# ScalarE's order in the last three scanning half steps: the states' high part ahead of the second activation

## The chip, the cores and the metric

The kernel runs on one core of a Trainium2 chip. The metric is device time in microseconds (us), the median of several executions. The engines are TensorE (PE, with weight loads shown as PEld), VectorE (DVE), ScalarE (ACT), GpSimd (POOL) and SyncE (SP, which issues DMAs). Each engine works through its own queue in order; semaphores release one engine's instructions after another's.

## The reference, cut to what matters

The input x has 4 sequences of 2048 tokens and 512 channels. Two diagonal complex state-space layers with 128 states run over it, one forward and one backward in time; then come a normalisation, a product with a ternary-quantised 512x512 weight, and a second normalisation:

```python
Lambda_bar = jnp.exp(Lam * Delta)
Bu = x @ B_bar.T                                   # complex
_, xs = associative_scan(_bin_op, (La, Bu), axis=1) # state recurrence over time
ys = jnp.real(xs @ C_tilde.T) + D * x
y = gelu(ys)                                       # exact gelu, per direction
x = layernorm(x + y_fwd + flip(y_bwd))
x = layernorm(x + x @ (ternary(weight) * scale).T)
```

## The kernel before, in words

Each sequence is cut into 4 chunks of 512 tokens, so there are 32 pairs of chunk and direction. The work goes in half steps, numbered q, whose order is planned at the top of the file. Of a chunk, TensorE makes the input product (`u_products`, into PSUM `pu` or `pf`). VectorE turns it by a rotation that makes the recurrence real (`rotate_in`), runs two scans (`scan`, L1175) and turns the result back (`turn_out`, L1183 and L1184; `states_out`, L1194 and L1195) into `st`. For accuracy each factor of a product is split into a rounded high part and a low part. ScalarE makes the high part of the states, `st_hi` (`states_high`, L646), and keeps the chunk's last state in `carry` (L649); GpSimd makes the low part `st_lo` (`states_low`, L959).

The output product of scan n (`y_products`) is done in two halves e = 0 and 1 of 256 channels, both in the same two PSUM banks `py`. Of each half, ScalarE first puts D * x into the banks (`seeds`, two instructions, L680); TensorE adds `ct_hi` by `st_hi` (L463), `ct_lo` by `st_hi` (L465), and then `ct_hi` by `st_lo` (L473); ScalarE takes the sum out with `gelu` (L705). So seeds(n + 1, 0) wait for gelu(n, 1), and `py` is free for the next chunk only then. TensorE raises `hi_used` when the last L465 of half 1 is done, four matmuls (L473) ahead of `y_done`, which releases gelu(n, 1).

When both directions of a chunk are summed (`add`, GpSimd, L998), the chunk is fed forward in two pairs of 128-token tiles. ScalarE scales the sum (`scaled`, L718, tile `r`) and makes its high part `s_hi` (`high`, L726); GpSimd makes the low part `s_lo` (`sum_low`, L983). TensorE transposes `r` into a PSUM bank (L495) and adds the high-part (L508) and low-part (L513) products with the ternary weight `wc` (`feed_forward`). VectorE gathers statistics (`sum_stats`, L1226; `tile_stats`, L1239), GpSimd makes the factors (`norm_factors`, L966 and L968), ScalarE writes `res` (`final`, L755), SyncE stores it.

The half steps that the change touches are q = 32, 33 and 34, in the loop at L837 on ScalarE. No input product is left in them; each has one scan, one output product (n = q - 4) and one pair of tiles. The loop's last turn, q = 35, has an output product but no scan. In half step q ScalarE makes the states of scan n + 1, the seeds of its first half, the high part of the next pair's sum, and a copy of the next scan's input into PSUM (`waiting_input`, L662), for which VectorE's scan of the next half step waits (`put_back`). `states_high(n)` has two waits and then its two instructions:

```python
if n:
    act.wait_ge(hi_used, n)
act.wait_ge(st_ready, n + 1)
nc.scalar.activation(st_hi[:, :, :], st[:, :, :], ACT.Copy).then_inc(st_hi_ready, 1)
```

`st_ready` comes from VectorE's L1195. TensorE's order in such a half step is y_products(n, 0), feed_forward of the pair's first tile, y_products(n, 1), feed_forward of the second tile, transposes of the next pair. VectorE's is sum_stats, scan, turn_out, states_out, two tile_stats, variance. GpSimd's is add(n, 0), states_low(n + 1), sum_low of the next pair, norm_factors, add(n, 1). In the main loop before (q from 10 to 30) ScalarE already has states_high ahead of the second `gelu`.

Of the kernel before, what the change touches and what calls it, by code (L numbers as in the profile page):

```python
# [51 lines left out]
def opens(s):  # L52

    b, c, d = s
    return NUMBER[s] < NUMBER[(b, c, 1 - d)]
# [97 lines left out]
def build(nc, x_d, bt_d, ct_d, wt_d, d_d, par_d, out_d):  # L153
# [5 lines left out]
    with ctx:  # L159
# [120 lines left out]
        def scan_of(q):  # L280
            return HALVES[q].scan if 0 <= q < len(HALVES) else None
# [300 lines left out]
        def _(act):  # L582
# [59 lines left out]
            def states_high(n):  # L642
# [4 lines that stand above are left out]
                b, _, d = SCANNED[n]  # L647
                edge = T - 1 if d == F_ else 0
                nc.scalar.activation(carry[:, d, b % 2, :], st[:, :, edge], ACT.Copy).then_inc(carried, 1)  # L649

            def waiting_input(q):

                s = HALVES[q].scan

                if q < LEAD:

                    act.wait_ge(rotated, MADE_AT[s] + 1)
                    act.wait_ge(wc_ready, HB)
                else:
                    act.wait_ge(rotated, min(max(MADE_AT[s] + 1, q), NV))  # L660
                    act.wait_ge(st_ready, NUMBER[s])
                nc.scalar.activation(banks(scan_banks(q))[:, ::-1, :], v[:, V_SLOT[s], :, :], ACT.Copy)\  # L662
                  .then_inc(put_back, 1)
# [19 lines left out]
            def seeds(n, e):  # L683
                seed(n, 2 * e)
                seed(n, 2 * e + 1)

            def gelu(n, e):
                s = SCANNED[n]
                key = s[0:2]
                if opens(s):  # L690
                    before = G_BEFORE[key]
                    if e == 0 and before is not None:

                        act.wait_ge(s_lo_ready, 2 * FEED_OF[before] + 2)
                        act.wait_ge(r_ready, 2 * FEED_OF[before] + 2)
                    elif e == 0 and G_SLOT[key] == 4:

                        act.wait_ge(ternary_ready, 1)
                    dst = g[:, G_SLOT[key], 2 * e:2 * e + 2, :]
                else:  # L700
                    if SECOND[s]:
                        act.wait_ge(added, 2 * (SECOND[s] - 1) + e + 1)
                    dst = g2[:, e, :, :]
                act.wait_ge(y_done, 2 * n + e + 1)
                nc.scalar.activation(dst, py[:, :, :], ACT.Gelu).then_inc(gelu_ready, 1)  # L705

            def summed(pair):
                f, e = divmod(pair, 2)
                key = FEEDS[f][0:2]
                act.wait_ge(added, 2 * SECOND[SECOND_OF[key]] + 2)  # L710
                return g[:, G_SLOT[key], :, W * e:W * e + W]

            def scaled(pair):
                if pair == 0:
                    act.wait_ge(scale_ready, 1)
                elif pair >= 2:
                    act.wait_ge(t_done, 2 * pair - 2)
                nc.scalar.activation(r[:, pair % 2, :, :], summed(pair), ACT.Identity, scale=inv_scale[:, 0:1]).then_inc(r_ready, 1)  # L718

            def high(pair):  # L720
                if pair >= 2:
                    act.wait_ge(ff_done, 2 * (pair - 1))
                else:

                    act.wait_ge(u_done, 2 * SECOND_HOME[-1] + 2)
                nc.scalar.activation(s_hi[:, pair % 2, :, :], summed(pair), ACT.Copy).then_inc(s_hi_ready, 1)  # L726
# [22 lines left out]
            def final(pair):  # L749
                act.wait_ge(shift_ready, pair + 1)  # L750
                for k in range(1 if pair == PAIRS[END] else 2):
                    tile = 2 * pair + k
                    if tile >= TB:
                        act.wait_ge(stored[tile % TB], 16 * (tile // TB))
                    nc.scalar.activation(res[:, tile % TB, :], feed_bank(pf, pu, pair, k), ACT.Identity,  # L755
                                         bias=shift[:, k:k + 1], scale=rstd[:, k:k + 1]).then_inc(final_ready, 1)
# [25 lines left out]
            for q in range(LEAD):  # L782
                n = Y_OF.get(q)
# [27 lines left out]
            for q in range(LEAD, TAIL_AT + 1):  # L811
                n = Y_OF[q]
# [24 lines left out]
            for q in range(TAIL_AT + 1, ALONE):  # L837
                n = Y_OF[q]
                if q == ALONE - 1:
                    high(PAIRS[ALONE])  # L840
                gelu(n, 0)
                seeds(n, 1)
                final(PAIRS[q - 1])
                scaled(PAIRS[q + 1])
                gelu(n, 1)
                if scan_of(q):
                    states_high(n + 1)
                    seeds(n + 1, 0)
                if q < ALONE - 1:
                    high(PAIRS[q + 1])  # L850
                if scan_of(q + 1):
                    waiting_input(q + 1)
# [497 lines left out]
```

## Time and profile before

| | us |
|---|---|
| median of 3 runs | 521.14 |
| lowest, highest | 520.52, 521.17 |
| the profiled execution: its time | 520.43 |
| the profiled execution: span of the core | 518.6 |
| granted TensorE clock (mean, share of full) | 0.998 |

The span runs from the first to the last instruction in the trace. In the page's table of engines, "busy" is the time in which at least one instruction of the engine is recorded, its share of the span in brackets, and the count of instructions behind it. In a list in order of time, a row has the start (us from the span's start), the duration, the engine, the line of the kernel, the operation, the tiles written and read, and in square brackets how long the engine sat idle before it and what released it. The chain of work that ended last is followed back from the last instruction; "issue" there is time in which nothing the profile shows was waited for.

### The profile page before, as it was taken

What the parts mean: (1) busy time and instruction counts of PE and PEld (TensorE: products, weight loads), DVE (VectorE), ACT (ScalarE), POOL (GpSimd) and SP (SyncE); (2) the same over time, 40 slices, a digit from 0 to 9 for tenths busy, and PEclk for the clock granted to TensorE, in tenths of its full rate; (3) what the DMA queues carried; (4) which work ended last, traced back from release to release, by engine and by line L of the source; (5) the groups of instructions that cost most, each with busy time, mean ns of one, the idle gap of its engine ahead of it and who ended that gap; (6) DMA issues with size and microseconds to landing.
All of it is one profiled execution on the core that took longest, in us unless ns stands there. A gap on an engine that the chain in (4) does not pass through costs nothing.

```text
span 518.6 us, 7147 instructions
## 1 busy us (share of the span) xinstructions
PE 506.7 (98%) x2322; PEld 413.0 (80%) x2322; DVE 412.7 (80%) x680; ACT 410.2 (79%) x669; POOL 383.1 (74%) x267
## 2 busy tenths in 40 slices
PE   8999999999999999999999999999999999999995
PEld 5588887878888888888888888888888887777784
DVE  8999999976794887983799577987579488887586
ACT  3766497698888888888879888898888878888873
POOL 7999367578767586868857787686876756699974
PEclk9999999999999999999999999999999999999999
DMA  8425989564458476384467836476445658541223
GB/s 285 201 83 162 217 197 250 161 150 162 162 130 233 125 203 204 134 216 118 142 164 218 228 123 174 125 216 175 164 162 121 149 137 244 125 160 42 83 112 132
DMA packets 24581, 85.41 MB, mean 165 GB/s; under 512 B 2912, under 2 KB 4192, under 8 KB 20448
## 3 DMA queue, kind: packets, MB, share of 16 engines
q1 hardware_dynamic: 19792, 68.04, 38.3%
q0 software_dynamic: 4608, 16.78, 17.9%
q8 instruction: 19, 0.31, 0.2%
q14 instruction: 18, 0.15, 0.1%
q10 hardware_dynamic: 144, 0.13, 0.1%
HBM read 68.16 MB, written 16.78 MB: 164 GB/s over the span
## 4 chain that ended last, share of the span: by engine, by line
PE 87%; ACT 4%; POOL 4%; issue 2%; DMA 1%; DVE 1%; SPq 0%; DVEq 0%; POOLq 0%; ACTq 0%
PE pu L437 19%; PE py L463 10%; PE py L465 10%; PE py L473 10%; PE pu L443 9%; PE pf L513 8%; PE pf L508 8%; PE pf L495 4%; PE pu L427 3%; POOL st_lo L959 2%; PE pu L513 2%; POOL s_lo L983 1%; PE pu L508 1%; PE pf L437 1%; ACT g L705 1%
## 5 line engine op out<-in xcount | busy, mean ns | idle before, releaser
L463 PE MATMUL py<-st_hi,ct_hi 128*128 128x512 f32 x256 | 102.5, 400 | 3.1 <-ACT py L680 3.0
L998 POOL TENSOR_TENSOR g<-g 128x1024 f32<-128x1024 f32 x32 | 76.7, 2401 | 33.7 <-ACT g L705 33.7
L465 PE MATMUL py<-st_hi,ct_lo 128*128 128x512 f32 x256 | 99.9, 390 | 0.0
L1145 DVE TENSOR_TENSOR prod<-pu,tab 128x1024 f32<-128x1024 f32 x30 | 36.7, 1223 | 69.8 <-PE pu L443 68.6
L983 POOL TENSOR_TENSOR s_lo<-g,s_hi 128x1024 fp32r<-128x1024 f32 x32 | 76.8, 2400 | 17.3 <-ACT s_hi L726 17.3
L959 POOL TENSOR_TENSOR st_lo<-st,st_hi 128x1024 fp32r<-128x1024 f32 x32 | 77.0, 2405 | 14.9 <-ACT st_hi L646 14.9
L680 ACT ACTIVATE py<-x_b,d_sb 128x512 f32<-128x512 f32 x124 | 80.8, 684 | 5.2 <-ACT g L705 0.4
L705 ACT ACTIVATE g<-py 128x1024 f32<-128x1024 f32 x64 | 65.0, 1016 | 21.5 <-PE py L473 21.5
L473 PE MATMUL py<-st_lo,ct_hi 128*128 128x512 f32 x256 | 68.7, 390 | 0.4 <-POOL st_lo L959 0.4
L947 POOL TENSOR_TENSOR x_lo<-x_a,x_hi 128x1024 fp32r<-128x1024 f32 x24 | 58.0, 2418 | 11.8 <-ACT x_hi L640 11.8
L437 PE MATMUL pu<-x_hi,bt_hi 128*128 128x512 f32 x200 | 61.8, 390 | 0.0
L437 PE MATMUL pu<-x_hi,bt_lo 128*128 128x512 f32 x200 | 61.6, 389 | 0.0
L463 PEld LDWEIGHTS py<-st_hi,ct_hi 128*128 128x128 f32 x256 | 48.1, 188 | 15.1 <-issue 5.6
L1175 DVE TENSOR_TENSOR_SCAN pu<-rho,carry,pu 128x512 f32<-128x512 f32 x44 | 54.1, 1276 | 4.4 <-ACT pu L662 4.0
L473 PEld LDWEIGHTS py<-st_lo,ct_hi 128*128 128x128 f32 x256 | 48.0, 188 | 11.0 <-POOL st_lo L959 0.8
L513 PE MATMUL pf<-wc,s_lo 128*128 128x512 f32 x208 | 55.9, 390 | 0.3
L508 PE MATMUL pf<-wc,s_hi 128*128 128x512 f32 x208 | 55.7, 390 | 0.0
L465 PEld LDWEIGHTS py<-st_hi,ct_lo 128*128 128x128 f32 x256 | 48.2, 188 | 9.0
L443 PE MATMUL pu<-x_lo,bt_hi 128*128 128x512 f32 x200 | 53.6, 390 | 0.0
L993 POOL DMA_DIRECT2D g<-x_dram x32 | 29.2, 911 | 27.1 <-ACT g L705 26.9
L646 ACT ACTIVATE st_hi<-st 128x1024 fp32r<-128x1024 f32 x32 | 33.7, 1054 | 19.1 <-DVE st L1195 10.6
L513 PEld LDWEIGHTS pf<-wc,s_lo 128*128 128x128 f32 x208 | 38.9, 188 | 9.1 <-POOL s_lo L983 1.1
(175 smaller groups left out, 1031.6 us busy)
## 6 DMA issues: line engine op xcount, KB each, us to landing
x_b<-x_dram SPq DMA_DIRECT2D x29, 1024.0 KB, 5.7
g<-x_dram POOLq DMA_DIRECT2D x32, 512.0 KB, 7.6
out_dram<-res SPq DMA_DIRECT2D x63, 256.0 KB, 2.0
x_a<-x_dram SPq DMA_DIRECT2D x28, 512.0 KB, 4.6
x_b<-x_dram SPq DMA_DIRECT2D x4, 512.0 KB, 7.3
g<-ct_dram SPq DMA_DIRECT2D x1, 1024.0 KB, 8.2
g<-wt_dram SPq DMA_DIRECT2D x1, 1024.0 KB, 11.0
x_a<-x_dram SPq DMA_DIRECT2D x1, 1024.0 KB, 8.7
```

The source lines that it names most:

```text
L437: nc.tensor.matmul(out[:, c, :], bt[:, h, 2 * d + c, :], hi[:, h, :], start=(h == 0 and bt is bt_hi), stop=False)
L443: mm = nc.tensor.matmul(out[:, c, :], bt_hi[:, h, 2 * d + c, :], lo[:, h, :], start=False, stop=(h == HB - 1))
L463: nc.tensor.matmul(py[:, k, :], ct_hi[:, 2 * d + c, P * h:P * h + P], st_hi[:, c, :], start=False, stop=False, skip_group_check=True)
L465: mm = nc.tensor.matmul(py[:, k, :], ct_lo[:, 2 * d + c, P * h:P * h + P], st_hi[:, c, :], start=False, stop=False, skip_group_check=True)
L473: mm = nc.tensor.matmul(py[:, k, :], ct_hi[:, 2 * d + c, P * h:P * h + P], st_lo[:, c, :], start=False, stop=(c == 1), skip_group_check=True)
L508: nc.tensor.matmul(bank, s_hi[:, pair % 2, h, P * k:P * k + P], wc[:, h, :], start=False, stop=False, skip_group_check=True)
L513: mm = nc.tensor.matmul(bank, s_lo[:, pair % 2, h, P * k:P * k + P], wc[:, h, :], start=False, stop=(h == HB - 1), skip_group_check=True)
L680: nc.scalar.activation(py[:, k, :], xb_of(n)[:, h, :], ACT.Identity, scale=d_sb[:, d, h:h + 1]).then_inc(seeded, 1)
L705: nc.scalar.activation(dst, py[:, :, :], ACT.Gelu).then_inc(gelu_ready, 1)
L959: nc.gpsimd.tensor_tensor(st_lo[:, :, :], st[:, :, :], st_hi[:, :, :].bitcast(f32), ALU.subtract).then_inc(st_lo_ready, 1)
L983: nc.gpsimd.tensor_tensor(s_lo[:, pair % 2, :, :], g[:, G_SLOT[FEEDS[f][0:2]], :, W * e:W * e + W], s_hi[:, pair % 2, :, :].bitcast(f32), ...
L998: nc.gpsimd.tensor_tensor(total, total, g2[:, e, :, :], ALU.add).then_inc(added, 1)
```

## The change

In the loop at L837, `states_high(n + 1)` goes from behind `gelu(n, 1)` to ahead of it. `seeds(n + 1, 0)` stay behind the `gelu`.

```diff
                 seeds(n, 1)
                 final(PAIRS[q - 1])
                 scaled(PAIRS[q + 1])
+                if scan_of(q):
+                    states_high(n + 1)
                 gelu(n, 1)
                 if scan_of(q):
-                    states_high(n + 1)
                     seeds(n + 1, 0)
                 if q < ALONE - 1:
                     high(PAIRS[q + 1])
```

## Rows read from the trace of the kernel before

**Rows 1.** The page's first part: busy time by engine.

```profile
PE 506.7 (98%) x2322; PEld 413.0 (80%) x2322; DVE 412.7 (80%) x680; ACT 410.2 (79%) x669; POOL 383.1 (74%) x267
```

**Rows 2.** The chain that ended last, 473 us to the end: start, us, what.

```profile
473.30 1.05 ACT st_hi L646
...
474.43 2.25 POOL st_lo L959
...
476.77 2.42 POOL s_lo L983
...
479.23 1.20 PE pf L513 x4
...
487.26 1.15 PE pu L508 x4
...
508.56 0.92 PE pu L513 x4
```

**Rows 3.** Who waited for whom, 449 to 485.1 us: total, times, longest.

```profile
PEld pf L513 <- POOL s_lo L983: 1.1, 2, 0.6
PEld pu L513 <- POOL s_lo L983: 0.6, 1, 0.6
```

**Rows 4.** ScalarE in order of time, half steps 32 to 35.

```profile
448.86 1.15 ACT L718 ACTIVATE r<-g,inv_scale 128x1024 f32<-128x1024 f32 x1
450.20 1.03 ACT L705 ACTIVATE g<-py 128x1024 f32<-128x1024 f32 x1 [0.19 <-PE py L473]
...
452.16 1.29 ACT L680 ACTIVATE py<-x_a,d_sb 128x512 f32<-128x512 f32 x2
...
461.45 1.00 ACT L705 ACTIVATE g<-py 128x1024 f32<-128x1024 f32 x1
...
463.39 1.29 ACT L680 ACTIVATE py<-x_b,d_sb 128x512 f32<-128x512 f32 x2
464.62 1.05 ACT L726 ACTIVATE s_hi<-g 128x1024 fp32r<-128x1024 f32 x1
...
472.38 1.03 ACT L705 ACTIVATE g<-py 128x1024 f32<-128x1024 f32 x1 [0.25 <-PE py L473]
...
474.34 1.29 ACT L680 ACTIVATE py<-x_b,d_sb 128x512 f32<-128x512 f32 x2
...
479.40 1.30 ACT L680 ACTIVATE py<-x_b,d_sb 128x512 f32<-128x512 f32 x2
```

**Rows 5.** VectorE's last states instruction, then ScalarE, in a main-loop half step.

```profile
423.83 0.68 DVE L1195 TENSOR_TENSOR st<-prod,pu 128x512 f32<-128x512 f32 x1
...
424.61 1.06 ACT L646 ACTIVATE st_hi<-st 128x1024 fp32r<-128x1024 f32 x1 [1.98 <-DVE st L1195]
...
425.66 1.01 ACT L705 ACTIVATE g<-py 128x1024 f32<-128x1024 f32 x1
426.76 1.30 ACT L680 ACTIVATE py<-x_b,d_sb 128x512 f32<-128x512 f32 x2
```

**Rows 6.** TensorE in order of time: the first output matmul of three halves.

```profile
464.21 0.47 PE L463 MATMUL py<-st_hi,ct_hi 128*128 128x512 f32 x1 [0.48 <-ACT py L680]
...
475.17 0.47 PE L463 MATMUL py<-st_hi,ct_hi 128*128 128x512 f32 x1 [0.19 <-ACT py L680]
...
480.27 0.43 PE L463 MATMUL py<-st_hi,ct_hi 128*128 128x512 f32 x1
```

**Rows 7.** VectorE in order of time, half steps 32 to 34: states and scans.

```profile
449.14 0.68 DVE L1195 TENSOR_TENSOR st<-prod,pu 128x512 f32<-128x512 f32 x1
...
455.48 2.46 DVE L1175 TENSOR_TENSOR_SCAN pu<-rho,carry,pu 128x512 f32<-128x512 f32 x2 [0.32 <-ACT pu L662]
...
460.97 0.68 DVE L1195 TENSOR_TENSOR st<-prod,pu 128x512 f32<-128x512 f32 x1
...
466.70 2.46 DVE L1175 TENSOR_TENSOR_SCAN pu<-rho,carry,pu 128x512 f32<-128x512 f32 x2 [0.61 <-ACT pu L662]
...
472.20 0.68 DVE L1195 TENSOR_TENSOR st<-prod,pu 128x512 f32<-128x512 f32 x1
```

## The prediction

> **What bounds the kernel now.** I began with the page's busy times: TensorE (PE) is busy for 98% of the span [rows 1], so a change elsewhere counts only where it opens or closes a gap on PE. Then I read the chain of work that ended last, in the stretch of the three half steps concerned (32, 33 and 34, from 449 to 485 us) and behind it. There the chain leaves PE: in half step 34 it runs ScalarE's states' high part, GpSimd's low part of the states, GpSimd's low part of the sums, and only then PE's low-part matmuls of the feed forward [rows 2]. From 487.26 to the last group of four at 508.56 the chain is PE alone, so whatever these half steps gain or lose goes to the end at full size. The waits of this stretch show how PE loses time: its feed-forward matmuls of L513 wait for GpSimd's `s_lo` in 0.6 + 0.6 + 0.6 us (1.7 us in all) [rows 3], and `py` matmuls wait for ScalarE's seeds, 0.48 us in half step 33 and 0.19 in 34 [rows 6]. Then I read the time-ordered list of ScalarE [rows 4] and of VectorE (DVE) [rows 5, 7], because the moved instruction waits for DVE's states.
>
> **The change, part by part.** Nothing is added or removed; two ScalarE instructions (`st_hi`, then the tiny `carry`) go ahead of the second `gelu`, three times. What changes is who waits for what.
>
> *Length of ScalarE's block.* In the old order the seeds begin 1.96 us after the `gelu` begins (450.20 to 452.16, 472.38 to 474.34; 1.94 in half step 33) [rows 4]. In the new order the block is `st_hi`, `carry`, `gelu`, seeds. The main loop runs it so already: 424.61, then `gelu` 425.66, then seed 426.76 [rows 5], 2.15 us. The new order is 0.19 longer even if nothing waits, because the seed must now follow the end of the `gelu` directly. So, with G the start of the old `gelu` and H that of the new `st_hi`, the seeds move by H - G + 0.19.
>
> *When H can be.* `st_hi` needs TensorE's release of the old `st_hi` and DVE's second states instruction (L1195). The release is four matmuls, some 0.92 us as four of the same size take [rows 2], ahead of the event that starts the `gelu`, so it is not what comes last. DVE's is: where `st_hi` is known to have waited for it, it began 0.78 us after L1195 began (423.83 to 424.61) [rows 5].
>
> *Half step 32.* L1195 begins at 449.14 [rows 7], so H = 449.92. The instruction ahead on ScalarE (448.86, 1.15 us long, some 0.09 of it overlapped) ends then too [rows 4]. G was 450.20. The seeds come at 452.07 instead of 452.16: 0.09 us gained.
>
> *Half step 33, the loop.* Now follow what the seeds set going. ScalarE's `s_hi` begins 1.23 us after the seeds (463.39 to 464.62) [rows 4], then the copy of the waiting input; DVE's scan waits for that copy (0.32 and 0.61 us idle, released by `pu` L662) and begins 3.32 and 3.31 us after the seeds; L1195 begins 5.49 and 5.50 us behind the scan (455.48 to 460.97, 466.70 to 472.20) [rows 7]. In the old order this ended in a `st_hi` that found the states ready, since the `gelu` covered DVE. In the new order it is closed: seeds, 3.31 to the scan, 5.50 to L1195, 0.78 to H, 2.15 to the next seeds, together 11.74 us a pass. The old passes were 11.23 us (452.16 to 463.39) and 10.95 us (463.39 to 474.34) [rows 4]. So the seeds of half step 33 come at 452.07 + 11.74 = 463.81, 0.42 late. PE's `py` matmuls start 0.82 behind the seeds there (464.21) [rows 6], already waiting for them: they are late by the same.
>
> *Half step 34.* 463.81 + 11.74 = 475.55 against 474.34: 1.21 us late. Seen from ScalarE: H is 473.40, G was 472.38, and the `gelu` that could have run is held behind `st_hi`, as are the seeds, `s_hi` and the copy behind it on that engine. PE waited 0.19 us at 475.17 for the seeds, starting 0.83 behind them [rows 6], so PE starts at 476.38, 1.21 late.
>
> *GpSimd.* It gets `st_hi` about 1.2 us earlier in half step 32, but its next work, `s_lo`, needs `s_hi`, which comes behind the seeds; so what is late next is `s_hi`. Half step 34: `s_hi` at 475.55 + 1.23 = 476.78; 1.13 to GpSimd's start (an instruction of 1.05 us and a release, as 473.30 to 474.43) gives 477.91; 2.46 to PE's L513 (476.77 to 479.23) gives 480.37 [rows 2]. That is 1.14 late, and the next `py` matmuls, 1.04 behind (480.27), would begin at 481.41. Their own seeds are 1.21 late (479.40 to 480.61), plus 0.83: 481.44 [rows 4, 6]. The later counts: 1.17 us.
>
> *After that* no seed or state is left, and PE, DVE and GpSimd all follow from this point; none of it is hidden. **Sum: -0.09 + (11.74 - 11.23) + (11.74 - 10.95) = +1.21 at the seeds, +1.17 at PE's last such start.** The profiled execution took 520.43 us, 0.71 below the median, so 521.60 on its own scale; on the median of 521.14 it is 522.3 us.
>
> *Bounds.* No row shows a late `gelu` in this stretch. From below, if the new block were no longer than the old (1.96, not 2.15), each pass is 0.19 shorter and the sum is 1.17 - 3 x 0.19 = 0.6. From above, 0.1 more release on each of the three blocks gives 1.5. I keep the main loop's 2.15, since that row is the same four instructions in the new order.
>
> **The rivals.** *The gaps close (faster).* If the states were ready by 0.19 us ahead of G in each pass, `st_hi` would cost the seeds nothing, GpSimd would start `s_lo` earlier, and up to the 1.7 us of waits at L513 [rows 3] would go: 519.4 us. For it: the chain does run `st_hi`, `st_lo`, `s_lo` [rows 2], and half step 32 meets the condition (449.92 against 450.20). Against it: in the other two H lies after G even in the old times (460.97 + 0.78 = 461.75 against 461.45; 472.98 against 472.38), and `s_lo` is bound by `s_hi` as soon as `st_lo` is out of the way. The Trainium skill, Perfetto Trace Analysis, section Optimization Strategy, says to take the gaps of the engine one wants to fill, find what instruction releases them, and make that start sooner. By that rule the edit is right and the time would fall; the trace supports the gaps, yet shows that the engine which has to act sooner is then blocked itself.
>
> *The delay doesn't compound (same).* If DVE's scan of half step 34 were not held by ScalarE's late copy, L1195 would stay at 472.20, H at 472.98 and the seeds at 475.13: 0.79 late, 521.9 us, 0.15%. Against it stands DVE's wait of 0.61 us for just that copy [rows 7]. Apart from this, releases shorter by some 0.05 us in each of the three blocks would bring my own sum just below what can be told; that is counted with the forecast below.
>
> **How the numbers follow.** A measurement of this kernel tells about 0.2%, 1.04 us, from no change. My sum is 0.13 us above that, so much of the chance for "same" comes from my own forecast: 0.85 for the loop (0.58 beyond the bound, 0.27 within it), 0.07 for the delay that doesn't compound, all same, and 0.08 for closing gaps. That gives faster 0.08, same 0.34, slower 0.58. The forecast's own range is 0.6 to 1.5 above the median, with the spread of the runs shown (0.65) partly added: 521.4 to 523.0. Reaching toward the other cases, 520.8 to 523.0.
>
> **What would show it.** On ScalarE `st_hi` of half steps 33 and 34 should be preceded by idle time released by DVE's L1195, about 0.2 and 0.9 us, with the second `gelu` directly behind `carry` and no wait of its own; three seeds at about 452.1, 463.8 and 475.6; `py` L463 with waits for the seeds of about 1.0 us in both of these half steps; GpSimd's `st_lo` followed by idle time released by `s_hi`; and the stretch from 487 on unchanged in length. If the scan starts of DVE stay at 455.5 and 466.7, the loop is not what I say. If PE's L513 finds `s_lo` ready in all three half steps and the seeds don't move, the first rival is right.

## The result, and the profile after

The changed kernel takes **521.77 us** in the median of 17 runs, the kernel before 520.58 us in 17 runs beside it: 1.19 us longer, ratio 1.0020 with a 95% interval of 1.0014 to 1.0026 (the ratio is not the quotient of the two medians, which is 1.0023). The prediction's sum was +1.17 us. The spans of the two profiled executions differ by the same, 519.8 against 518.6 us. Lines of VectorE and GpSimd are one higher than before (L1196 is the old L1195).

First ScalarE in order of time, the rows that answer to [rows 4]:

```profile
446.37 1.30 ACT L680 ACTIVATE py<-x_b,d_sb 128x512 f32<-128x512 f32 x2
...
449.98 1.05 ACT L646 ACTIVATE st_hi<-st 128x1024 fp32r<-128x1024 f32 x1
450.94 0.19 ACT L649 ACTIVATE carry<-st 128x2 f32<-128x2 f32 x1
451.04 1.01 ACT L705 ACTIVATE g<-py 128x1024 f32<-128x1024 f32 x1
452.14 1.30 ACT L680 ACTIVATE py<-x_a,d_sb 128x512 f32<-128x512 f32 x2
...
461.74 1.06 ACT L646 ACTIVATE st_hi<-st 128x1024 fp32r<-128x1024 f32 x1 [0.29 <-DVE st L1196]
...
462.79 1.00 ACT L705 ACTIVATE g<-py 128x1024 f32<-128x1024 f32 x1
463.89 1.30 ACT L680 ACTIVATE py<-x_b,d_sb 128x512 f32<-128x512 f32 x2
...
473.49 1.06 ACT L646 ACTIVATE st_hi<-st 128x1024 fp32r<-128x1024 f32 x1 [0.82 <-DVE st L1196]
...
475.64 1.30 ACT L680 ACTIVATE py<-x_b,d_sb 128x512 f32<-128x512 f32 x2
...
484.59 1.03 ACT L705 ACTIVATE g<-py 128x1024 f32<-128x1024 f32 x1 [0.21 <-PE py L473]
```

What to see: in half step 32 the new `st_hi` follows its neighbour without a wait. In 33 and 34 there is a new idle time before it, released by VectorE's states, and in 34 no `gelu` runs in that time any more. The distances of the seeds are 463.89 - 452.14 = 11.75 us and 475.64 - 463.89 = 11.75 us, where they were 11.23 and 10.95.

VectorE in order of time and TensorE's list, the answers to [rows 7] and [rows 6]:

```profile
455.46 2.46 DVE L1176 TENSOR_TENSOR_SCAN pu<-rho,carry,pu 128x512 f32<-128x512 f32 x2 [0.24 <-ACT pu L662]
...
467.22 2.46 DVE L1176 TENSOR_TENSOR_SCAN pu<-rho,carry,pu 128x512 f32<-128x512 f32 x2 [1.17 <-ACT pu L662]
...
472.71 0.68 DVE L1196 TENSOR_TENSOR st<-prod,pu 128x512 f32<-128x512 f32 x1
```

```profile
464.73 0.47 PE L463 MATMUL py<-st_hi,ct_hi 128*128 128x512 f32 x1 [1.04 <-ACT py L680]
...
476.48 0.47 PE L463 MATMUL py<-st_hi,ct_hi 128*128 128x512 f32 x1 [1.02 <-ACT py L680]
...
481.50 0.47 PE L463 MATMUL py<-st_hi,ct_hi 128*128 128x512 f32 x1
```

The scan of half step 34 waits for ScalarE's copy 1.17 us instead of 0.61: the lateness of one half step's seeds comes round as the lateness of the next one's states. On TensorE the waits for the seeds in half steps 33 and 34, 0.48 and 0.19 us before, are now 1.04 and 1.02 us.

The chain of work that ended last (start, us, what) shows one turn of the loop, from one `st_hi` (461.74) to the next (473.49). Before, it ran here through GpSimd and TensorE [rows 2]:

```profile
461.74 0.07 ACT st_hi L646
...
462.70 0.19 ACT carry L649
462.89 0.92 ACT g L705
...
463.89 0.07 ACT py L680
...
465.19 0.98 ACT s_hi L726
466.18 0.92 ACT pu L662
...
467.22 2.47 DVE pu L1176 x2
...
472.80 0.61 DVE st L1196
...
473.49 1.07 ACT st_hi L646
...
474.63 2.35 POOL st_lo L960
476.98 0.99 issue
...
478.01 2.41 POOL s_lo L984
...
480.46 1.20 PE pf L513 x4
```

`st_hi`, `gelu`, seeds, high part of the sum, copy, scan, states, `st_hi`: a ring through two engines that the old order left open. The 0.99 us of "issue" between `st_lo` and `s_lo` is GpSimd, free, waiting for `s_hi`; the summary of who waited for whom (us in total, times, longest), over 449 to 486 us, names this wait:

```profile
POOL s_lo L984 <- ACT s_hi L726: 3.1, 3, 1.0
...
DVE pu L1176 <- ACT pu L662: 1.4, 2, 1.2
ACT st_hi L646 <- DVE st L1196: 1.1, 2, 0.8
PEld pf L513 <- POOL s_lo L984: 1.1, 2, 0.5
PEld pu L513 <- POOL s_lo L984: 0.5, 1, 0.5
```

So the aim of an earlier `st_lo` was met in two half steps and bought next to nothing. Counted from half step 32's first seeds, `st_lo` begins 1.21 us earlier in 32 and 0.67 in 33, but 0.13 later in 34, where `st_hi` itself is late. The waits of TensorE's weight loads (PEld) at L513 are 1.6 us in sum, where they were 1.7 [rows 3], because `s_lo` waits for `s_hi` in all three half steps.

### The profile page after: what moved, and what is told of

Its sections match the earlier page's. It is cut to its first block, busy times and chain, and to the rows that moved or that the text cites. A ratio compares the mean times of both kernels' runs of the same rounds, so it can differ in the third digit from the quotient of the medians.

```text
span 519.8 us, 7147 instructions
## 1 busy us (share of the span) xinstructions
PE 506.6 (97%) x2322; PEld 412.8 (79%) x2322; DVE 412.7 (79%) x680; ACT 410.6 (79%) x669; POOL 383.1 (74%) x267
## 4 chain that ended last, share of the span: by engine, by line
PE 85%; ACT 6%; DVE 3%; issue 3%; POOL 2%; DMA 1%; SPq 0%; DVEq 0%; POOLq 0%; ACTq 0%
PE pu L437 19%; PE py L463 10%; PE py L465 10%; PE py L473 10%; PE pu L443 9%; PE pf L513 8%; PE pf L508 8%; PE pf L495 4%; PE pu L427 3%; PE pu L508 1%; PE pu L513 1%; PE pf L437 1%; ACT g L705 1%; DMA x_b<-x_dram 1%; ACT py L680 1%
## 5 line engine op out<-in xcount | busy, mean ns | idle before, releaser
L513 PE MATMUL pf<-wc,s_lo 128*128 128x512 f32 x208 | 55.9, 390 | 0.2
L508 PE MATMUL pf<-wc,s_hi 128*128 128x512 f32 x208 | 55.7, 390 | 0.0
L513 PEld LDWEIGHTS pf<-wc,s_lo 128*128 128x128 f32 x208 | 38.9, 188 | 9.1 <-POOL s_lo L984 1.1
```

Of the source, the lines that this page charges most:

```text
L508: nc.tensor.matmul(bank, s_hi[:, pair % 2, h, P * k:P * k + P], wc[:, h, :], start=False, stop=False, skip_group_check=True)
L513: mm = nc.tensor.matmul(bank, s_lo[:, pair % 2, h, P * k:P * k + P], wc[:, h, :], start=False, stop=(h == HB - 1), skip_group_check=True)
```

## The experiments

The effects are about as large as the spread of the runs, so each kernel was both timed and measured in its trace, from the start of half step 32's first seeds (446.37 above) to the start of half step 35's second `gelu` (484.59 above). Before, the two marks are:

```profile
446.30 1.30 ACT L680 ACTIVATE py<-x_b,d_sb 128x512 f32<-128x512 f32 x2
...
483.34 1.03 ACT L705 ACTIVATE g<-py 128x1024 f32<-128x1024 f32 x1 [0.23 <-PE py L473]
```

That is 37.04 us; after, it is 38.22 us, 1.18 longer. Each stretch is read from one execution. In the runs by half step the theory is the loop; the rival is that the new block itself costs, whatever the states do. The later runs name their own rivals.

**The new order in one half step at a time.** The edit, for half step 32 (for 33 and 34 the number alone differs):

```diff
+                if q in (32,):
+                    states_high(n + 1)
                 gelu(n, 1)
                 if scan_of(q):
-                    states_high(n + 1)
+                    if q not in (32,):
+                        states_high(n + 1)
                     seeds(n + 1, 0)
```

Half step 32:

> The new order in half step 32 alone. Theory (the states are late only in 33 and 34, and there they close a loop through the seeds): here the states are ready 0.28 us before the old activation started, so st_hi doesn't wait; seeds 0.09 us earlier, s_lo 0.1 to 0.2 earlier, sum about -0.15 us, ratio about 0.9997. Rival (the new block of four instructions, with the second activation and s_hi later in it, is what costs, alike in each half step): +0.4 us, a third of the whole, ratio 1.0008.

Half step 33:

> The new order in half step 33 alone. Theory: H is 461.75 (states) against an activation at 461.45, seeds at 463.90 instead of 463.39; half step 34, in the old order, still starts its activation when TensorE is done, so the delay is carried but doesn't grow: seeds there 0.46 late, sum +0.46 us, ratio 1.0009; st_hi in 33 with some 0.3 us idle released by DVE, none in 34. Rival (same cost in each half step): +0.4 us. The two don't differ here; the run is for the sum with the next one.

Half step 34:

> The new order in half step 34 alone. Theory: H is 472.98 against an activation at 472.38, so the seeds of half step 34 come 0.79 us late; sum +0.75 us, ratio 1.0014, st_hi with about 0.45 to 0.5 us of idle released by DVE (the old idle for TensorE no longer shows). With the other two alone, -0.15 + 0.46 + 0.75 = 1.06, and the whole change should be 0.1 above that since half step 34's states come later behind 33's seeds. Rival (same cost in each half step): +0.4 us, ratio 1.0008.

| new order in | stretch, us | against before | median, us | ratio and interval |
|---|---|---|---|---|
| 32 | 446.63 to 483.43: 36.80 | -0.24 | 520.47 (before 520.95) | 0.9992 (0.9983 to 1.0001) |
| 33 | 446.73 to 484.22: 37.49 | +0.45 | 521.50 | 1.0009 (1.0000 to 1.0018) |
| 34 | 446.53 to 484.35: 37.82 | +0.78 | 521.46 | 1.0012 (1.0003 to 1.0021) |
| all three | 446.37 to 484.59: 38.22 | +1.18 | 521.77 (before 520.58) | 1.0020 (1.0014 to 1.0026) |

The same move gains in one place and loses in another, so it has no fixed price: the rival's equal thirds are out. The intervals of 32 and 34 don't overlap either; by itself the gain in 32 is not told from no change by the timing and rests on the trace. The traces give the theory's steps. ScalarE with the new order in half step 33 alone (L1198 here is the old L1195):

```profile
462.19 1.06 ACT L646 ACTIVATE st_hi<-st 128x1024 fp32r<-128x1024 f32 x1 [0.21 <-DVE st L1198]
...
473.29 1.03 ACT L705 ACTIVATE g<-py 128x1024 f32<-128x1024 f32 x1 [0.20 <-PE py L473]
474.21 1.05 ACT L646 ACTIVATE st_hi<-st 128x1024 fp32r<-128x1024 f32 x1
```

and in half step 34 alone:

```profile
463.65 1.29 ACT L680 ACTIVATE py<-x_b,d_sb 128x512 f32<-128x512 f32 x2
...
473.24 1.06 ACT L646 ACTIVATE st_hi<-st 128x1024 fp32r<-128x1024 f32 x1 [0.82 <-DVE st L1198]
...
475.39 1.30 ACT L680 ACTIVATE py<-x_b,d_sb 128x512 f32<-128x512 f32 x2
```

In the first, the next half step has the old order, its `gelu` fills the time until the late states arrive, and `st_hi` follows it without a wait: the delay is carried, not increased (0.53 us late at the seeds of half step 33, 0.48 at those of 34). Its `st_hi` in half step 33 waited 0.21 us, where some 0.3 had been expected. In the second the pass is 475.39 - 463.65 = 11.74 us, the loop's length again. The expectation had put `st_hi`'s idle time there at 0.45 to 0.5 us; it is 0.82, since the wait for TensorE that stood before the old `gelu` is counted in it now. The three parts add up to 0.99 us and the whole is 1.18, 0.19 more. Of this, 0.10 is there at the seeds of half step 34, which come -0.17, +0.48 and +0.82 us against before in the parts and +1.23 in the whole: that is the compounding, as large as expected. The other 0.09 arises behind these seeds, where each of the four kernels takes 0.03 to 0.07 us less than the old one; no run here says why.

**Earlier states.** If the wait for the states is the cause, the loss must go when they come sooner. The scans of half steps 33 and 34 were made over half of their columns, which leaves out half of these states, so that the output of the last chunks differs:

```diff
                     init = 0.0 if begins else carry[:, d, b % 2, k:k + 1]
-                    op = V.tensor_tensor_scan(z, rho[:, d:d + 1].to_broadcast([P, T]), xs, init, ALU.mult, ALU.add)
+                    w = T // 2 if q in (33, 34) else T
+                    z, xs = z[:, :w], xs[:, :w]
+                    op = V.tensor_tensor_scan(z, rho[:, d:d + 1].to_broadcast([P, w]), xs, init, ALU.mult, ALU.add)
```

In the new order:

> The new order in all three half steps, and the scans of half steps 33 and 34 made over half of their columns, so that the states come about 1.2 us earlier (the output differs in the last chunks). Theory: st_hi no longer waits for DVE in any of the three and the loss is gone: -0.1 to -0.2 us against the kernel before, ratio about 0.9998, seeds at about 452.1, 463.4 and 474.2. Rival (the longer block, the later second activation, or s_lo waiting for s_hi costs by itself): most of the loss stays, +0.8 to +1.2 us.

In the old order:

> The old order, with the scans of half steps 33 and 34 made over half of their columns (the output differs in the last chunks); the partner of the run in the new order. Theory: in the old order the states are not what st_hi waits for in these half steps, so earlier states bring nothing: 0.0 us, ratio 1.0000 within 0.1 us, and the seeds stay at about 452.2, 463.4 and 474.3. Rival (earlier states bring as much in either order, so that the run in the new order got back its loss for another reason): about -1 us, ratio 0.998.

In the new order the stretch is 446.56 to 483.43, 36.87 us (-0.17), median 520.63 against 520.95 us, ratio 0.9995 (0.9986 to 1.0003). In the old order it is 446.95 to 484.02, 37.07 us (+0.03), 520.79 against 520.76 us, ratio 1.0002 (0.9994 to 1.0011). ScalarE in the new order with the shortened scans:

```profile
461.53 1.04 ACT L646 ACTIVATE st_hi<-st 128x1024 fp32r<-128x1024 f32 x1
462.57 1.01 ACT L705 ACTIVATE g<-py 128x1024 f32<-128x1024 f32 x1
463.67 1.30 ACT L680 ACTIVATE py<-x_b,d_sb 128x512 f32<-128x512 f32 x2
...
472.34 1.05 ACT L646 ACTIVATE st_hi<-st 128x1024 fp32r<-128x1024 f32 x1
473.38 1.01 ACT L705 ACTIVATE g<-py 128x1024 f32<-128x1024 f32 x1
474.49 1.30 ACT L680 ACTIVATE py<-x_b,d_sb 128x512 f32<-128x512 f32 x2
```

`st_hi` no longer waits, `gelu` and seeds keep the new order's distances (1.04 and 1.10), and the whole loss is gone. Earlier states are worth 1.35 us to the new order and nothing to the old one. This pair of runs shows the cause. The four instructions in the new order, the `gelu` behind `st_hi` and an `s_lo` that waits for `s_hi` are all still there, without the loss: the 0.19 us by which the block is longer are made up by `st_hi` beginning 0.18 us (half step 33) and 0.30 us (34) ahead of the old `gelu`, counted from the first seeds.

**Shortening the loop elsewhere.** With the change, the copy for the next scan was put ahead of the high part of the sum:

```diff
-                if q < ALONE - 1:
-                    high(PAIRS[q + 1])
                 if scan_of(q + 1):
                     waiting_input(q + 1)
+                if q < ALONE - 1:
+                    high(PAIRS[q + 1])
```

> The change, and besides it ScalarE's copy of the waiting input ahead of the high part of the sum in half steps 32 and 33. This shortens the loop that the theory names by 0.95 us a pass (seeds, copy, scan, states, st_hi, seeds: about 10.8 instead of 11.75). If that loop were all that holds the seeds, nearly the whole loss would go: at most +0.2 us, ratio 1.0004. The theory says that it is not all: s_hi comes 0.95 us later, and with it GpSimd's s_lo, TensorE's low-part matmuls, GpSimd's add and ScalarE's scaled sum, which then holds st_hi in place of the states: seeds of half step 33 about 0.5 us later than with the change alone, about +1.8 us against the kernel before, ratio 1.0034, st_hi without idle time released by DVE, and TensorE's L513 with waits for s_lo of over 1 us.

It took 522.16 against 520.75 us, ratio 1.0026 (1.0016 to 1.0037); the stretch is 446.76 to 485.02, 38.26 us, 1.22 longer than before. ScalarE in half step 33, and GpSimd ahead of that:

```profile
461.60 1.16 ACT L718 ACTIVATE r<-g,inv_scale 128x1024 f32<-128x1024 f32 x1 [0.98 <-POOL g L999]
462.65 1.05 ACT L646 ACTIVATE st_hi<-st 128x1024 fp32r<-128x1024 f32 x1
```

```profile
455.82 2.37 POOL L984 TENSOR_TENSOR s_lo<-g,s_hi 128x1024 fp32r<-128x1024 f32 x1 [1.94 <-ACT s_hi L726]
...
459.09 4.77 POOL L999 TENSOR_TENSOR g<-g 128x1024 f32<-128x1024 f32 x2
```

`st_hi` no longer waits for VectorE, as expected, yet nothing is won: the late `s_hi` holds GpSimd for 1.94 us (1.01 with the change alone), and its add, for which ScalarE waited 0.47 us with the change alone, now keeps it waiting 0.98 us. The seeds of half step 33 are 0.51 us later than with the change alone, as expected, and the weight loads at L513 wait up to 1.4 us. The rival (the ring of states alone) is out. The size was missed, +1.2 in the trace and about +1.4 in the medians instead of +1.8: half step 34's pass came out at 475.98 - 464.79 = 11.19 us. There ScalarE has no wait for the add, only 0.30 us for GpSimd's `shift` (L969), so GpSimd's queue held it less than the expectation had taken.

**The good part alone, and a little more.** The new order in half step 32, and in 33 and 34 the old one with `carry` behind the seeds:

```diff
                 nc.scalar.activation(st_hi[:, :, :], st[:, :, :], ACT.Copy).then_inc(st_hi_ready, 1)
+                if keep:
+                    keep_last(n)
+
+            def keep_last(n):
                 b, _, d = SCANNED[n]
...
+                        states_high(n + 1, keep=False)
                     seeds(n + 1, 0)
+                    if q != 32:
+                        keep_last(n + 1)
```

> The new order in half step 32 alone, and in 33 and 34 the old order with the small carry instruction behind the seeds instead of ahead of them. Theory: -0.15 us from the first part; 0.09 us earlier seeds in each of 33 and 34 from the second, where TensorE waits for the seeds; sum -0.3 us, ratio 0.9994, so at most just measurable. Rival (TensorE in these half steps is held by GpSimd's s_lo as much as by the seeds): -0.15 us, no more than the first part alone.

The stretch is 446.64 to 483.44, 36.80 us, just that of half step 32 alone; 520.58 against 520.76 us, ratio 0.9997 (0.9988 to 1.0006). The seeds of 33 and 34 do come 0.09 and 0.12 us earlier than with half step 32 alone, but the waits of the weight loads at L513 grow from 1.7 to 1.9 us: the rival was right here. A version 0.24 us faster in the trace is what these runs point to, below what the timing can tell.

**The change once more, beside these runs.**

> The change itself once more on the chip of these runs, as the yardstick of the others: +1.0 to +1.2 us by the theory, ratio 1.0020 to 1.0023.

521.79 against 520.76 us, ratio 1.0021 (1.0012 to 1.0031), and the stretch is 446.42 to 484.64, 38.22 us, the same to the hundredth.

## Why the prediction was right

**Half step 32**: `st_hi` without a wait, seeds 0.09 earlier; measured 452.14 - 446.37 = 5.77 against 5.86 us from the half step's first seeds, 0.09.

**The loop**: 11.74 us a pass was put together from pieces of the old trace; both passes are 11.75. That half step 34's loss comes partly from 33's (the rival in which it doesn't compound) is shown by the scan's wait of 1.17 us and by the seeds of half step 34, 0.10 us later in the whole than the parts add up to. The two waits of `st_hi` were forecast at about 0.2 and 0.9 us and are 0.29 and 0.82.

**TensorE and the end**: waits for the seeds of about 1.0 us were forecast and are 1.04 and 1.02; the last late start, 481.50, is 1.23 behind the old one, or 1.16 when the 0.07 by which the stretch begins later is taken off, for a forecast of 1.17. Behind the stretch nothing changes, as forecast: from half step 35's second `gelu` to the start of ScalarE's last `final` (L755) it is 31.09 us before (483.34 to 514.43) and 31.08 after (484.59 to 515.67).

**GpSimd**: the forecast named `s_hi` as what is late once `st_lo` is out of the way; the waits of 1.0 us three times are that. This is why the rival in which the gaps close failed even in half step 32, where its condition holds: with the new order there alone `s_lo` begins 0.18 us earlier, though `st_lo` is 1.21 earlier, and 0.24 us came of it, not a third of 1.7. That price was also too high: the 1.7 us of [rows 3] are waits of the weight loads (PEld). The matmuls of L513 themselves begin 1.21 to 1.23 us behind those of L508 in the three waits, and 0.91 us where nothing waits, some 0.3 us late each.

**The median** was forecast at 522.3 and is 521.77. The base was off, since the median of three runs (521.14) lay 0.56 us above that of the 17. The difference came out within 0.02 us of the sum, in the medians (1.19) and in the stretch (1.18). The stretch supports the sum step by step; that the medians agree so closely is luck, since the ratio's interval reaches from 0.7 to 1.4 us. "Slower", the likeliest case at 0.58, rested on a sum just above 0.2%; the measured ratio, 1.0020, lies on that line and its interval on both sides of it, so the runs don't decide between "slower" and "same".

## What to carry to other kernels

Before moving an instruction ahead of another on an engine that works in order, compare when its own inputs arrive with when the other could have run; in the traces the same move gained 0.24 us where the inputs were there and lost 0.45 and 0.78 us where they were 0.3 and 0.6 us late. Then follow what waits behind it once around, back to its own input: if it returns, the length of that ring, added up from the old trace, is the new time of a pass, unless something else comes later still: with the copy moved ahead the ring was shorter and nothing was won. In the old order the `gelu` that went first hid the wait for the states; order by arrival, half step by half step, rather than by what looks most urgent in the chain.

## What the runs showed beside this

The executions differ less in the stretch studied than ahead of it. The same instruction, half step 32's first seeds, starts between 446.30 and 446.95 us in these traces, though all the kernels are alike up to there, while the stretch behind it was 38.22 us in both executions of the changed kernel, and 37.04 and 37.07 us in the old order with whole and with halved scans. The run that began at 446.95 has a span of 519.2 us where the kernel before had 518.6. What moves the first 447 us was not looked into. For a change of 1 us a stretch between two marks of one trace said more than one run's total.
